# A DLRM tower in one kernel: where the transposes, the products and the weight preparation stand in a pass

## The chip, the core and the metric

One NeuronCore of one Trainium2 chip runs the whole program. The metric is the time of one execution on the device in microseconds (us). TensorE multiplies, VectorE and ScalarE copy and convert, GpSimd issues the gathers (indirect DMAs), and SP issues most other DMAs from one queue, in order.

## What is computed

For each of 2048 samples, 26 embedding rows of 128 values are looked up and stacked with the dense row. All pairwise dot products of the 27 vectors (351 per sample) and the dense row go through a three-layer perceptron.

```python
e = jnp.stack([tbl_0[ids[:, 0]], ..., tbl_25[ids[:, 25]]], axis=1)
T = jnp.concatenate([r_dense[:, None, :], e], axis=1)      # 2048 x 27 x 128
Z = jnp.einsum('bnd,bmd->bnm', T, T)
z = Z[:, iu0, iu1]                                         # n < m
h = jnp.concatenate([z, r_dense], axis=1)
h = jnp.maximum(h @ W_top1 + b_top1, 0.0)                  # 479 x 512
h = jnp.maximum(h @ W_top2 + b_top2, 0.0)                  # 512 x 256
y = h @ W_top3
```

## The kernel before

The samples are worked in eight passes of 256, each of two tiles of 128. Ten of the small tables (1000 rows) stay in SBUF; their rows are fetched by TensorE, as a product of the table with a one-hot matrix that VectorE makes from the ids (`look_up`, L710; one-hot L460). The table is held as a high and a low part in fp32r, so each lookup is 16 matmuls of 256 columns. The other 16 tables stay in DRAM; GpSimd gathers their rows sample by sample (L408, 32 gathers per pass), and TensorE transposes them and the dense row (`turn`, L699; 17 transposes per tile in five groups g = 0 to 4). ScalarE copies the results of both into `xt` (L573 for a lookup, L562 for a group of transposes).

`products` (L724) multiplies each pair of samples with itself, in four units per tile, into the banks `zps`; unit u goes to bank u % 2. VectorE takes the even units and ScalarE the odd ones into `zb` (`take_z`, L446). The pair terms then go through DRAM: SP writes `bounce` (L237, eight DMAs) and reads its diagonals back into `zs` (L245, 15 DMAs), one pass behind. ScalarE rounds `zs` to `zs_hi` (L611, after lookup 7), VectorE forms `zs_lo` (L488), and the perceptron of the pass before runs inside this pass: layer 1 in two halves (L730 to L732, waits for `zs_lo`), layer 2 (the same lines) and layer 3 (L762).

Lookups, transposes and layers share four PSUM banks `ring` in a fixed order (`FILLS`); a fill waits until the one four before it has been taken. The order on each engine is written out by hand in its `one_pass`. On TensorE a steady pass is: transposes g0, g1 of tile 0, lookup 0, g2, g3, lookup 1, g4, lookups 2 to 9, layer 1 first half, products (0,0), (0,1), layer 1 second half, products (0,2), (0,3), layer 2, the five groups of tile 1, layer 3, products (1,0) to (1,3).

On SP, `next_tile(i, k)` waits until tile k of pass i is transposed, and loads the indices (L264) and the dense rows (L268) of the same tile of pass i + 1. GpSimd needs these indices before it can gather for that tile. The ids of the lookups (`ids_wide`, L281) are loaded on the same queue.

Pass 0 is special. The ten tables come in as `PIECES` through four stages in `zs` and `zb`; ScalarE writes the high part (L616) and copies the raw values to the `zps` banks in two halves (L620), and VectorE forms the low part (L496). `w2` and `w1` follow as pieces 10 to 12. The first products of pass 0 need the `zps` banks and so wait for the last piece (`piece_lo`, 2 * 13).

Of the kernel before, what the change touches and what calls it, by code (L numbers as in the profile page):

```python
# [53 lines left out]
def dlrm_tower(nc, dense, ids, ids_rows, tables, w1, w2, b2, w3, out):  # L54
# [67 lines left out]
    with ExitStack() as ctx:  # L122
# [34 lines left out]
        zps = [psum(f"zps{e}", [P, UNIT, HALF]) for e in range(2)]  # L157

# [11 lines left out]
        PIECES = [("table", t) for t in range(NT)] + [("w2", 0)] + [("w1", c) for c in range(0, C1, WPC)]  # L170
# [10 lines left out]
        stage_loaded = [sem(f"stage_loaded{h}") for h in range(len(stage))]  # L181
        piece_hi = sem("piece_hi")
# [79 lines left out]
        def _(sp):  # L262
# [21 lines left out]

            load_idx(0, 0)
            load_ids_wide(0, 0)
            sp.wait_ge(stage_zero, len(stage))
            for n, (kind, x) in enumerate(PIECES):
# [3 lines left out]
                if kind == "table":  # L292
                    rows = tables[TABLED[x]]
                    sp.dma_start(to[:, 0:FULL * P], rows[0:FULL * P, :].rearrange("(p c) d -> p (c d)", c=FULL)
                                 ).then_inc(loaded, 16)
                    if ROWS[x] > FULL * P:
                        sp.dma_start(to[0:ROWS[x] - FULL * P, FULL * P:], rows[FULL * P:ROWS[x], :]
                                     ).then_inc(loaded, 16)
                elif kind == "w2":
                    sp.dma_start(to.rearrange("p (c o) -> p c o", o=H2), w2.rearrange("(c p) o -> p c o", p=P)  # L300
                                 ).then_inc(loaded, 16)
                else:
                    sp.dma_start(to.rearrange("p (c o) -> p c o", o=H1), w1[:, x:x + WPC, :]
                                 ).then_inc(loaded, 16)
# [11 lines left out]

            sp.dma_start(w3s[:], w3).then_inc(small_loaded, 16)
# [23 lines left out]
            def next_tile(i, k):  # L341

                sp.wait_ge(ring_full, fill_number(i, ("turn", k, TG - 1)) + 1)
                sp.sem_inc(sp_passed, 1)
                load_tile(i + 1, k)

            def one_pass(i):
# [30 lines left out]
        def piece_dmas(kind, x):  # L378
            return 2 if kind == "table" and ROWS[x] % P else 1
# [10 lines left out]
        def piece_split(kind, x):  # L390
            if kind == "table":
                return [table[:, x, h, :, :].rearrange("p c d -> p (c d)") for h in range(2)]
            if kind == "w2":
                return [w[:, :, :].rearrange("p c o -> p (c o)") for w in (w2_hi, w2_lo)]
            return [w[:, x:x + WPC, :].rearrange("p c o -> p (c o)") for w in (w1_hi, w1_lo)]
# [56 lines left out]
        def _(dve):  # L452
# [38 lines left out]
            def piece_to_lo(n):  # L491
                hi, lo = piece_split(*PIECES[n])
                dve.wait_ge(piece_hi, n + 1)
                for e in range(2):
                    dve.wait_ge(piece_raw, 2 * n + e + 1)
                    nc.vector.tensor_tensor(lo[:, half_piece(e)], raw_half(e), hi[:, half_piece(e)].bitcast(F32),  # L496
                                            ALU.subtract).then_inc(piece_lo, 1)

            def one_pass(i, mlp, last):
# [4 lines left out]
                if i_is(i, 0):  # L504
                    for n in range(NT, len(PIECES)):
                        piece_to_lo(n)

                    dve.wait_ge(piece_raw, 2 * len(PIECES))
# [9 lines left out]
                if not last:  # L518
                    make_onehot(i + 1, 1)
# [3 lines left out]
                if not last:  # L523
                    make_onehot(i + 1, 2)
# [347 lines left out]
```

## Time and profile before

| | us |
|---|---|
| median of 3 runs | 378.08 |
| lowest, highest | 377.18, 378.94 |
| the profiled execution | 377.81 |
| its span on the core | 375.7 |

The profile is of the one execution of 377.81 us. Times in the rows count from the start of its span. A row of a timeline gives the start, the duration of the instructions merged in it, engine and line, output and input with shapes, how many there are (x), and in brackets how long the engine stood idle before and what released it. An fp32 matmul shows as two in these counts. PE is TensorE, DVE is VectorE, ACT is ScalarE, POOL is GpSimd, SPq is SP's DMA queue.

### The profile page before, as it was taken

What the parts mean: (1) busy time and instruction counts of PE and PEld (TensorE: products, weight loads), DVE (VectorE), ACT (ScalarE), POOL (GpSimd) and SP (SyncE); (2) the same over time, 40 slices, a digit from 0 to 9 for tenths busy, and PEclk for the clock granted to TensorE, in tenths of its full rate; (3) what the DMA queues carried; (4) which work ended last, traced back from release to release, by engine and by line L of the source; (5) the groups of instructions that cost most, each with busy time, mean ns of one, the idle gap of its engine ahead of it and who ended that gap; (6) DMA issues with size and microseconds to landing.
All of it is one profiled execution on the core that took longest, in us unless ns stands there. A gap on an engine that the chain in (4) does not pass through costs nothing.

```text
span 375.7 us, 10741 instructions
## 1 busy us (share of the span) xinstructions
PE 332.5 (88%) x4208; PEld 317.3 (84%) x4208; DVE 236.9 (63%) x184; ACT 165.5 (44%) x280; POOL 249.0 (66%) x270
## 2 busy tenths in 40 slices
PE   0767776899999999999999999999999999998665
PEld 0766665899899998999899989999899989988564
DVE  4699885497349761987359744987189635932120
ACT  3679853242543425442453344342644255343212
POOL 5777777777777777777777776777677777701200
PEclk9989989899999999999999999999999999999969
DMA  6997846454276523666256427673276737502300
GB/s 153 319 295 234 147 108 153 132 127 103 59 166 167 103 80 82 205 126 102 71 198 142 111 57 139 181 106 88 75 205 129 105 71 183 133 12 60 98 1 1
DMA packets 42336, 47.23 MB, mean 126 GB/s; under 512 B 21100, under 2 KB 34948, under 8 KB 42318
## 3 DMA queue, kind: packets, MB, share of 16 engines
q1 hardware_dynamic: 33918, 29.89, 35.0%
q0 software_dynamic: 8384, 17.09, 16.4%
q8 instruction: 12, 0.20, 0.2%
q14 instruction: 6, 0.05, 0.0%
q10 hardware_dynamic: 16, 0.01, 0.0%
HBM read 38.09 MB, written 8.86 MB: 125 GB/s over the span
## 4 chain that ended last, share of the span: by engine, by line
PE 73%; POOL 11%; issue 6%; DMA 4%; ACT 4%; SPq 2%; DVE 1%; POOLq 0%
PE ring L710 36%; PE zps L724 13%; POOL emb L408 11%; PE ring L699 7%; PE ring L730 6%; PE ring L731 5%; PE ring L732 5%; ACT xt L562 2%; DMA emb<-tbl,idx 2%; DMA bounce<-zb 1%; SPq L237 1%; SPq L245 1%; DMA idx<-ids 0%; DMA zs<-bounce 0%; DVE zs_lo L488 0%
## 5 line engine op out<-in xcount | busy, mean ns | idle before, releaser
L408 POOL DMA_INDIRECT emb<-tbl,idx x256 | 244.5, 955 | 82.2 <-issue 76.7
L460 DVE TENSOR_TENSOR onehot<-ids_wide,row_of 128x2048 fp32r<-128x2048 int32 x80 | 179.6, 2281 | 41.0 <-PE ring L710 35.8
L710 PE MATMUL ring<-onehot,table 128*128 128x256 f32 (+1 forms) x1280 | 164.3, 290 | 19.4 <-DVE table L496 11.4
L710 PEld LDWEIGHTS ring<-onehot,table 128*128 128x128 f32 (+1 forms) x1280 | 159.9, 196 | 20.8 <-issue 11.8
L573 ACT COPY xt<-ring 128x256 f32<-128x256 f32 x80 | 55.2, 690 | 78.6 <-PE ring L710 77.4
L724 PEld LDWEIGHTS zps<-xt 128*54 128x54 f32 x2048 | 55.2, 132 | 11.3 <-issue 5.7
L724 PE MATMUL zps<-xt 128*54 128x54 f32 x2048 | 58.7, 217 | 5.3 <-ACT xt L562 3.7
L446 DVE COPY zb<-zps 118x432 f32<-118x432 f32 x32 | 19.3, 603 | 44.7 <-PE zps L724 44.7
L562 ACT COPY xt<-ring 128x512 f32<-128x512 f32 (+1 forms) x80 | 44.7, 643 | 6.2 <-PE ring L699 5.8
L699 PE MATMUL ring<-ident,emb 128*128 128x128 f32 x272 | 36.7, 278 | 6.8 <-DMA emb<-tbl,idx 6.5
L730 PE MATMUL ring<-zs_hi,w_hi 117*128 117x256 f32 (+2 forms) x128 | 38.1, 297 | 4.7 <-DVE zs_lo L488 4.7
L699 PEld LDWEIGHTS ring<-ident,emb 128*128 128x128 f32 x272 | 30.6, 141 | 8.8 <-issue 5.0
L731 PE MATMUL ring<-zs_lo,w_hi 117*128 117x256 f32 (+2 forms) x128 | 37.1, 290 | 0.0
L732 PE MATMUL ring<-zs_hi,w_lo 117*128 117x256 f32 (+2 forms) x128 | 36.7, 287 | 0.0
L446 ACT COPY zb<-zps 118x432 f32<-118x432 f32 x32 | 16.6, 520 | 43.9 <-PE zps L724 40.4
L730 PEld LDWEIGHTS ring<-zs_hi,w_hi 117*128 117x128 f32 (+2 forms) x128 | 25.2, 197 | 5.7 <-issue 5.2
L470 DVE SCALAR_TENSOR_TENSOR h_lo<-ring,h_hi 128x512 fp32r<-128x512 f32 x16 | 11.1, 692 | 29.3 <-ACT h_hi L579 29.3
L579 ACT ACTIVATE h_hi<-ring 128x512 fp32r<-128x512 f32 x16 | 9.6, 598 | 41.9 <-PE ring L732 41.9
L732 PEld LDWEIGHTS ring<-zs_hi,w_lo 117*128 117x128 f32 (+2 forms) x128 | 25.4, 198 | 0.0
L731 PEld LDWEIGHTS ring<-zs_lo,w_hi 117*128 117x128 f32 (+2 forms) x128 | 25.3, 198 | 0.0
L730 PE MATMUL ring<-h_hi,w_hi 128*128 128x256 f32 x64 | 18.7, 292 | 1.6 <-DVE h_lo L470 1.6
L731 PE MATMUL ring<-h_lo,w_hi 128*128 128x256 f32 x64 | 17.9, 279 | 0.0
(34 smaller groups left out, 151.1 us busy)
## 6 DMA issues: line engine op xcount, KB each, us to landing
ids_wide<-ids_rows SPq DMA_DIRECT2D x80, 128.0 KB, 5.1
bounce<-zb SPq DMA_DIRECT2D x32, 182.2 KB
emb<-tbl,idx POOLq DMA_INDIRECT x256, 4.3
zb<-tbl SPq DMA_DIRECT2D x7, 448.0 KB
bounce<-zb SPq DMA_DIRECT2D x30, 87.8 KB
zs<-bounce SPq DMA_DIRECT2D x84, 27.0 KB
zs<-tbl SPq DMA_DIRECT2D x3, 448.0 KB
emb<-dense SPq DMA_DIRECT2D x16, 64.0 KB
```

What stands on the lines that cost most here:

```text
L408: pool.indirect_dma_start(emb[:, k, x, :], None, tables[f], bass.IndirectOffsetOnAxis(ap=idx[:, k, f:f + 1].bitcast(U32), axis=0),).then_i ...
L446: last = copy(zb[0:ZROWS, :, s0:s0 + UNIT], zps[e][0:ZROWS, :, 0:COLS].rearrange("p g m -> p m g"))
L460: nc.vector.tensor_tensor(onehot[:, t % BUFS, :, :], ids_wide[:, t % SLOTS, :].unsqueeze(1).to_broadcast([P, TC, NS]), row_of[:].unsqueeze ...
L470: nc.vector.scalar_tensor_tensor(out=h1_lo[:, 2 * x:2 * x + 2, :].rearrange("p o s -> p (o s)"), in0=ring[bank(i, ("l1", x))][:], scalar=0 ...
L562: nc.scalar.copy(xt[:, k, :, fs[0]:fs[-1] + 1], ring[bank(i, what)][:, 0:len(fs) * P].rearrange("p (f s) -> p s f", f=len(fs))).then_inc(r ...
L573: nc.scalar.copy(xt[:, :, :, NG + t], ring[bank(i, what)][:, 0:NS].rearrange("p (k s) -> p k s", k=TILES)).then_inc(ring_taken, 1)
L699: last = nc.tensor.transpose(ps[:, x * P:(x + 1) * P], emb[:, k, f, :], ident[:])
L710: last = nc.tensor.matmul(ps[:, 0:NS], table[0:kk, t, h, c, :], onehot[0:kk, t % BUFS, c, :], start=(c == 0 and h == 0), stop=(c == TC - 1 ...
L724: last = nc.tensor.matmul(zps[e][h * HALF:h * HALF + COLS, g, 0:COLS], pair, pair, start=True, stop=True)
L730: nc.tensor.matmul(ps, w_hi, x_hi, start=first, stop=False)
L731: nc.tensor.matmul(ps, w_hi, x_lo, start=False, stop=False)
L732: return nc.tensor.matmul(ps, w_lo, x_hi, start=False, stop=last_one)
```

## The change

Four things move; the arithmetic stays as it is.

1. In passes 1 to 7, the first tile's transposes stand after lookups 4 (g0, g1), 5 (g2, g3) and 6 (g4); no transpose stands ahead of lookup 0 any more.
2. The second tile's transposes stand between products (0,3) and layer 2, and layer 3 between products (1,1) and (1,2). ScalarE's order follows.
3. In SP's `one_pass`, `next_tile(i, 0)` stands behind the bounce reads instead of between the bounce writes and the ids loads.
4. In pass 0, the four units of products of tile 0 stand ahead of tile 1's transposes. The weights are no pieces any more: six pieces of 512 columns go through three homes (two halves of the `zs` stage and `h2`) and a PSUM bank of their own, `raw_bank`, and ScalarE's and VectorE's steps for them are strewn between the takes of z and the one-hots for pass 1. The first products wait for the ten tables only; layer 1 waits for the weights.

```diff
-    TURNS_AFTER = {0: (2, 3), 1: (4,)}
+    TURNS_AFTER = {4: (0, 1), 5: (2, 3), 6: (4,)}
...
-    OPEN = TURN0[:2] + LOOKS[:1] + TURN0[2:4] + LOOKS[1:2] + TURN0[4:]
+    OPEN = [what for t in range(NT) for what in LOOKS[t:t + 1] + [TURN0[g] for g in TURNS_AFTER.get(t, ())]]
...
-        "steady": OPEN + LOOKS[2:] + LAST[:3] + TURN1 + LAST[3:],
-        "last": OPEN + LOOKS[2:] + TURN1 + LAST,
+        "steady": OPEN + LAST[:2] + TURN1 + LAST[2:],
+        "last": OPEN + TURN1 + LAST,
...
+        raw_bank = psum("raw_bank", [P, STAGE // 2])
...
+        WEIGHTS = [("w1", c) for c in range(C1)] + [("w2", c) for c in range(0, O1, W2C)]
+        weight_stage = [stage[0][:, 0:HALF_STAGE], stage[0][:, HALF_STAGE:], h2[:, :, :].rearrange("p o s -> p (o s)")]
...
+            next_tile(0, 0)
+            for n in range(HOMES):
+                load_weight(n)
...
                 bounce_out(i - 1, WRITE)
-                next_tile(i, 0)
                 for t in range(SLOTS + BUFS, NT):
                     load_ids_wide(i, t)
                 bounce_in(i - 1, READ)
+                next_tile(i, 0)
...
-            next_tile(0, 0)
             for t in range(SLOTS):
                 load_ids_wide(1, t)
+            for n in range(HOMES, len(WEIGHTS)):
+                load_weight(n)
             next_tile(0, 1)
...
+            def weight_to_lo(n):
+                hi, lo = weight_split(*WEIGHTS[n])
+                dve.wait_ge(weight_raw, n + 1)
+                nc.vector.tensor_tensor(lo, raw_bank[:], hi.bitcast(F32), ALU.subtract).then_inc(weight_lo, 1)
...
+            def weight_to_hi(n):
+                raw = weight_stage[n % HOMES]
+                act.wait_ge(weight_loaded[n], 16)
+                nc.scalar.copy(weight_split(*WEIGHTS[n])[0], raw).then_inc(weight_hi, 1)
+                if n > 0:
+                    act.wait_ge(weight_lo, n)
+                act.wait_ge(weight_hi, n + 1)
+                nc.scalar.copy(raw_bank[:], raw).then_inc(weight_raw, 1)
...
             def layer1(i, x):
                 ps = open_bank(i, ("l1", x))
+                pe.wait_ge(weight_lo, len(WEIGHTS))
...
                 products(i, 0, 2)
                 products(i, 0, 3)
+                for g in range(TG):
+                    turn(i, 1, g)
                 if early:
                     layer(i, ("l2",))
-                if not i_is(i, 0):
-                    for g in range(TG):
-                        turn(i, 1, g)
+
+                pe.wait_ge(ring_taken, fill_number(i, ("turn", 1, TG - 1)) + 1)
+                products(i, 1, 0)
+                products(i, 1, 1)
                 if early:
                     layer(i, ("l3",))
-
-                pe.wait_ge(ring_taken, fill_number(i, ("turn", 1, TG - 1)) + 1)
-                for u in range(UNITS):
-                    products(i, 1, u)
+                products(i, 1, 2)
+                products(i, 1, 3)
```

The places as they stand on the engines follow; a row is a line of the kernel, the operation, output and input, the shape and how many stand in a row.

TensorE, pass 0, before: lookups 0 to 4, tile 0's transposes, lookups 5 to 9, then 16 of tile 1's transposes ahead of the products of two units.
```order
L710 MATMUL ring<-onehot,table 128x256 x80
L699 MATMUL ring<-ident,emb 128x128 x17
L710 MATMUL ring<-onehot,table 128x256 x80
L699 MATMUL ring<-ident,emb 128x128 x16
L724 MATMUL zps<-xt 54x54 x32
L699 MATMUL ring<-ident,emb 128x128
L724 MATMUL zps<-xt 54x54 x96
```

TensorE, pass 0, after (L756 is the lookup, L745 the transpose, L770 the products).
```order
L756 MATMUL ring<-onehot,table 128x256 x80
L745 MATMUL ring<-ident,emb 128x128 x17
L756 MATMUL ring<-onehot,table 128x256 x80
L770 MATMUL zps<-xt 54x54 x64
L745 MATMUL ring<-ident,emb 128x128 x17
L770 MATMUL zps<-xt 54x54 x64
```
All of tile 1's transposes now stand between the products of the two tiles.

TensorE, the end of a steady pass, before: the last group of transposes, layer 3, the products of the second tile.
```order
L699 MATMUL ring<-ident,emb 128x128
L688 REGISTER_ALU
L762 MATMUL ring<-h,w3s 1x256 x2
L811 REGISTER_ALU
L717 REGISTER_ALU
L724 MATMUL zps<-xt 54x54 x32
L717 REGISTER_ALU
L724 MATMUL zps<-xt 54x54 x32
```

TensorE, the same place after: the last matmuls of layer 2 (L776 to L778), then the products with layer 3 (L809) in their middle.
```order
L778 MATMUL ring<-h_hi,w_lo 128x256
L846 REGISTER_ALU
L763 REGISTER_ALU
L770 MATMUL zps<-xt 54x54 x32
L734 REGISTER_ALU
L807 REGISTER_ALU
L809 MATMUL ring<-h,w3s 1x256 x2
L763 REGISTER_ALU
L770 MATMUL zps<-xt 54x54 x32
```
The transposes are gone from here; they stand ahead of layer 2.

VectorE, the end of pass 0, before: the last table piece, the one-hot of lookup 9, the weights, the fill with ones, then one-hots for pass 1 (L460) and takes of z (L446).
```order
L496 TENSOR_TENSOR table<-zps,table 128x512 x2
L460 TENSOR_TENSOR onehot<-ids_wide,row_of 128x2048
L496 TENSOR_TENSOR w_lo<-zps,w_hi 128x512 x6
L509 MEMSET zs 128x256
L460 TENSOR_TENSOR onehot<-ids_wide,row_of 128x2048
L446 COPY zb<-zps 118x54x8
L460 TENSOR_TENSOR onehot<-ids_wide,row_of 128x2048
L446 COPY zb<-zps 118x54x8
L460 TENSOR_TENSOR onehot<-ids_wide,row_of 128x2048
L446 COPY zb<-zps 118x54x8
L481 COPY zs<-xt 128x4x32 x2
L446 COPY zb<-zps 118x54x8
```

VectorE, the same place after, from the first take of z on (L482 one-hot, L524 weight, L468 take of z, L503 dense copy).
```order
L468 COPY zb<-zps 118x54x8
L524 TENSOR_TENSOR w_lo<-raw_bank,w_hi 128x512
L482 TENSOR_TENSOR onehot<-ids_wide,row_of 128x2048
L468 COPY zb<-zps 118x54x8
L524 TENSOR_TENSOR w_lo<-raw_bank,w_hi 128x512
L482 TENSOR_TENSOR onehot<-ids_wide,row_of 128x2048
L524 TENSOR_TENSOR w_lo<-raw_bank,w_hi 128x512
L468 COPY zb<-zps 118x54x8
L524 TENSOR_TENSOR w_lo<-raw_bank,w_hi 128x512 x2
L557 MEMSET zs 128x256
L503 COPY zs<-xt 128x4x32 x2
L468 COPY zb<-zps 118x54x8
```
The weights stand between the takes of z, and two of them and the fill stand between the third take and the last.

## Rows read from the trace of the kernel before

**Rows 1.** The page, busy us, share of the span and instructions, TensorE's row.
```profile
PE 332.5 (88%) x4208; PEld 317.3 (84%) x4208; DVE 236.9 (63%) x184; ACT 165.5 (44%) x280; POOL 249.0 (66%) x270
```

**Rows 2.** The page, the chain that ended last, shares of the span by engine.
```profile
PE 73%; POOL 11%; issue 6%; DMA 4%; ACT 4%; SPq 2%; DVE 1%; POOLq 0%
```

**Rows 3.** Timeline of TensorE, pass 2 (start, us, instruction, idle before).
```profile
106.31 1.09 PE L699 MATMUL ring<-ident,emb 128*128 128x128 f32 x8
...
111.96 15.68 PE L710 MATMUL ring<-onehot,table 128*128 128x256 f32 x128
...
139.93 2.06 PE L699 MATMUL ring<-ident,emb 128*128 128x128 f32 x17
142.19 1.02 PE L762 MATMUL ring<-h,w3s 128*1 128x256 f32 x4 [0.20 <-ACT xt L562]
143.63 3.53 PE L724 MATMUL zps<-xt 128*54 128x54 f32 x128 [0.41 <-ACT xt L562]
147.18 1.09 PE L699 MATMUL ring<-ident,emb 128*128 128x128 f32 x8
```

**Rows 4.** Timeline of TensorE, passes 0 and 1.
```profile
36.84 2.14 PE L710 MATMUL ring<-onehot,table 128*128 128x256 f32 x16 [1.99 <-DVE onehot L460]
...
49.39 0.72 PE L699 MATMUL ring<-ident,emb 128*128 128x128 f32 x4 [2.31 <-DMA emb<-tbl,idx]
50.04 3.23 PE L724 MATMUL zps<-xt 128*54 128x54 f32 x64
...
67.33 1.09 PE L699 MATMUL ring<-ident,emb 128*128 128x128 f32 x4 [4.23 <-DMA emb<-tbl,idx]
...
86.58 0.28 PE L730 MATMUL ring<-zs_hi,w_hi 118*128 118x256 f32 x1
```

**Rows 5.** Stretch of 1 us: TensorE's busy time, granted clock, DMA share, GB/s.
```profile
50.00:51.00 1.00, 1.00 (x21) 0.50 0.33 78
```

**Rows 6.** Timeline of ScalarE, pass 0 and the last pass.
```profile
45.81 0.69 ACT L573 COPY xt<-ring 128x256 f32<-128x256 f32 x1 [0.46 <-PE ring L710]
...
47.23 1.11 ACT L620 COPY zps<-zs 128x512 f32<-128x512 f32 x2
...
337.24 2.58 ACT L562 COPY xt<-ring 128x512 f32<-128x512 f32 x5
```

**Rows 7.** Timeline of VectorE, pass 0.
```profile
47.94 1.29 DVE L496 TENSOR_TENSOR w_lo<-zps,w_hi 128x512 fp32r<-128x512 f32 x2 [1.79 <-ACT zps L620]
...
51.83 0.61 DVE L446 COPY zb<-zps 118x432 f32<-118x432 f32 x1
52.35 2.28 DVE L460 TENSOR_TENSOR onehot<-ids_wide,row_of 128x2048 fp32r<-128x2048 int32 x1
...
57.78 0.45 DVE L481 COPY zs<-xt 128x128 f32<-128x128 f32 x2
```

**Rows 8.** Timeline of SP's issues, passes 1 and 6.
```profile
60.40 6.94 SPq L237 DMA_DIRECT2D bounce<-zb  x8
...
270.81 6.01 SPq L237 DMA_DIRECT2D bounce<-zb  x8
...
281.00 5.59 SPq L245 DMA_DIRECT2D zs<-bounce  x15
```

**Rows 9.** Timeline of all engines, end of pass 6's lookups.
```profile
289.73 1.23 DVE L488 TENSOR_TENSOR zs_lo<-zs,zs_hi 128x1024 fp32r<-128x1024 f32 x1 [0.61 <-ACT zs_hi L611]
...
291.19 0.28 PE L730 MATMUL ring<-zs_hi,w_hi 118*128 118x256 f32 x1
```

**Rows 10.** GpSimd's timeline; then landing of index loads, and of gathers.
```profile
83.67 0.94 POOL L408 DMA_INDIRECT emb<-tbl,idx  x1 [0.30 <-issue]
...
327.24 0.95 POOL L408 DMA_INDIRECT emb<-tbl,idx  x1 [0.30 <-issue]
...
DMA to landing us min/median/max: 1.6/3.9/7.1
...
DMA to landing us min/median/max: 2.6/4.3/7.1
```

More of the change, by code:

```diff
@@ L181, in dlrm_tower @@
         stage_loaded = [sem(f"stage_loaded{h}") for h in range(len(stage))]
+        weight_loaded = [sem(f"weight_loaded{n}") for n in range(len(WEIGHTS))]
+        weight_hi = sem("weight_hi")
+        weight_raw = sem("weight_raw")
+        weight_lo = sem("weight_lo")
         piece_hi = sem("piece_hi")
@@ L291, in _ @@
                 loaded, to = stage_loaded[STAGE_OF[n]], stage[STAGE_OF[n]]
[L292 to L303, printed above, removed]
+                rows = tables[TABLED[x]]
+                sp.dma_start(to[:, 0:FULL * P], rows[0:FULL * P, :].rearrange("(p c) d -> p (c d)", c=FULL)
+                             ).then_inc(loaded, 16)
+                if ROWS[x] > FULL * P:
+                    sp.dma_start(to[0:ROWS[x] - FULL * P, FULL * P:], rows[FULL * P:ROWS[x], :]
                                  ).then_inc(loaded, 16)
@@ L315, in _, with load_weight @@
                     load_ids_wide(0, n - len(stage) + SLOTS)
+            def load_weight(n):
+                kind, c = WEIGHTS[n]
+                to = weight_stage[n % HOMES]
+                if n >= HOMES:
+                    sp.wait_ge(weight_raw, n - HOMES + 1)
+                elif n % HOMES < 2:
+                    sp.wait_ge(piece_raw, 2 * max(x for x in range(NT) if STAGE_OF[x] == 0) + 2)
+                if kind == "w2":
+                    sp.dma_start(to.rearrange("p (c o) -> p c o", o=H2),
+                                 w2[c * P:(c + W2C) * P, :].rearrange("(c p) o -> p c o", p=P)
+                                 ).then_inc(weight_loaded[n], 16)
+                else:
+                    sp.dma_start(to, w1[:, c, :]).then_inc(weight_loaded[n], 16)
+            next_tile(0, 0)
+            for n in range(HOMES):
+                load_weight(n)
             sp.dma_start(w3s[:], w3).then_inc(small_loaded, 16)
@@ L378, in piece_dmas @@
         def piece_dmas(kind, x):
-            return 2 if kind == "table" and ROWS[x] % P else 1
+            return 2 if ROWS[x] % P else 1
         def piece_loaded(n):
@@ L491, in piece_to_lo @@
             def piece_to_lo(n):
[L492 removed]
+                hi, lo = piece_split(n)
                 dve.wait_ge(piece_hi, n + 1)
@@ L504, in one_pass @@
                 if i_is(i, 0):
-                    for n in range(NT, len(PIECES)):
-                        piece_to_lo(n)
-                    dve.wait_ge(piece_raw, 2 * len(PIECES))
-                    nc.vector.memset(zs[:, 0, :], 1.0).then_inc(bias_step, 1)
-                    dve.wait_ge(bias_step, 1)
+                    weight_to_lo(0)
                 if not i_is(i, 0):
@@ L630, in one_pass @@
             def one_pass(i, mlp, last=False):
-                if not i_is(i, 0):
-                    take_turns(i, 0, range(2))
                 for t in range(NT):
@@ L774, in one_pass @@
             def one_pass(i, mlp, last):
-                if not i_is(i, 0):
-                    for g in range(2):
-                        turn(i, 0, g)
                 for t in range(NT):
@@ L788, in one_pass @@
                     layer(i, ("l1", 0))
-                if i_is(i, 0):
-                    for g in range(RING):
-                        turn(i, 1, g)
                 pe.wait_ge(ring_taken, fill_number(i, ("look", NT - 1)) + 1)
@@ L795, in one_pass @@
                 products(i, 0, 1)
-                if i_is(i, 0):
-                    for g in range(RING, TG):
-                        turn(i, 1, g)
                 if early:
```

58 lines of the change are left out of this document (38 added, 20 removed).

## The prediction

> **What bounds the kernel now.** Read the busy shares first: TensorE is busy 88% of the span of 375.7 us [rows 1]. The chain that ended last says the same, 73% of it on TensorE and 11% on GpSimd [rows 2]. Then TensorE's timeline. A steady pass runs from the first transposes at 106.31 to the next ones at 147.18, 40.87 us, and it is packed but for the place around layer 3: the second tile's transposes end, layer 3 waits 0.20 us, and the products wait 0.41 us more for ScalarE's copy of those transposes [rows 3]. GpSimd, the second engine to watch, issues a gather every 1.25 us (0.94 busy and 0.30 issue, 32 per pass), so 40.0 us per pass, close behind TensorE; its last one starts at 327.24 and one lands in 4.3 us in the median [rows 10]. So two clocks of almost one speed run beside each other, and what one gains is capped by the other.
>
> In the first two passes TensorE is not packed: it stands 2.31 us before 49.39 and 4.23 us before 67.33, both for gathers, and runs the products of 50.04 at half speed (64 in 3.23 us, against 128 in 3.53 us later) [rows 3, 4].
>
> **Steady passes.** No instruction is added or dropped there; they are moved. (1) The second tile's transposes now stand ahead of layer 2. ScalarE's five copies take 2.58 us [rows 6]; layer 2's 24 matmuls, one per 0.12 us, run 2.9 us and hide them. Products then start with no wait, and layer 3 stands behind two units of products (1.7 us), which hide layer 2's two activations. Layer 3's own four passes, 1.02 us, stay; from the end of the transposes (139.93 + 2.06, less 0.15 of drain: 141.85) to the products (143.63) it is 1.78 us, of which 1.08 is work. I take 0.70 us saved per pass (bounds 0.41, the one wait alone, and 0.80), six times (passes 1 to 6): **-4.2 us**. (2) The first tile's transposes move behind lookups 5 to 7: the same 17 transposes, 0.0. The cover on VectorE: a one-hot (2.28 us [rows 7]) waits for the lookup three before it. Eight lookups take 15.5 us (15.68 with the drain [rows 3]) and the 17 transposes among them 1.9, so VectorE has 17.4 us for seven one-hots of 2.28, 16.0. (3) On SP's queue the index and row load for the next first tile moves behind the 15 bounce reads. The reads then have two loads less ahead of them. The index load now starts 6.0 + 4.2 + 5.6 = 15.8 us after the bounce writes do [rows 8] and lands 1.6 to 7.1 us later [rows 10]; GpSimd, which wants it once per 40 us, asked for it at 83.67 in pass 1. Its price is rival (a). (4) Layer 1 waits for zs_lo, and in the pass of 270.81 us that came at 289.73 + 1.23 = 290.96, 0.23 us ahead of layer 1 at 291.19 [rows 8, 9]. The offset of both from the start of the pass does not change, so I add 0, and up to 0.5 per pass as a bound.
>
> **Pass 0 and the start of pass 1.** This is a new chain between ScalarE and VectorE, which I write out. Lookup 9 is taken at 45.81 + 0.69 = 46.5 [rows 6]; products (0,0) and (0,1) run to 48.3. ScalarE splits weight 0 by two passes of 512 columns (1.11 us for two, 1.25 with the wait between them) to 47.5; VectorE subtracts (1.29 us for two, so 0.65) to 48.2, makes a one-hot (2.28) to 50.4, and takes z (0.61) to 51.0 [rows 6, 7]. TensorE stands 2.7 us. Behind the 2.31 us wait of before the granted clock was 0.50 [rows 5], its lower level of 1.2 GHz, so I take the next two units at 1.6 us each, to 54.2. ScalarE takes z to 54.8, splits weight 2 to 56.0, takes the five transposes to 58.6. Products (1,0) and (1,1) run to 60.4; VectorE is free at 60.5 behind weight 3 and takes z to 61.1; the last two units end at 62.9. Here pass 1 starts its lookups, 3 us later than before, but they no longer wait 4.23 us for a gather.
>
> What counts is the last take of z, since bounce, split and layer 1 hang on it. VectorE still has weight 4 (62.9), weight 5 (64.25), the fill with ones, two dense copies (0.45) and the z: 65.6. From there: bounce writes 6.5 (between 6.94 and 6.01), their landing 4.2 (276.8 to 281.0), reads 5.6 (to 286.6), then 3.1 of landing and of ScalarE's split before VectorE's begins (289.73), and 1.25 for that [rows 8, 9]. Layer 1 of pass 1 starts at 65.7 + 20.7 = **86.4**, against 86.58 before [rows 4]: **-0.2 us**. Ten lookups (19.4) and 17 transposes (1.9) would be through at 84.2, so TensorE stands 2.2 us there. Bounds of this term: z 1.5 us earlier if the clock holds in pass 0 (-1.7), 1.5 later if it drops a second time before products (1,0) (+1.3).
>
> The last pass is unchanged in what it holds, and so is the tail. **Sum: 377.81 (the profiled execution, span 375.7) - 4.2 - 0.2 = 373.4 us.** That execution lies 0.27 us under the median of 378.08; I leave the difference out.
>
> **Rivals.**
> (a) *GpSimd becomes the bound.* SP reaches the index load for pass 2 at about 82.1, and GpSimd wants it at 83.67. Index loads landed in 3.9 us in the median [rows 10]. With 3.9 GpSimd starts at 86.0 and its last gather between 86.0 + 191 x 1.25 = 324.7 and 86.0 + (327.24 - 83.67) = 329.6, in the middle 327.2, landing 4.3 later at 331.5; TensorE wants it where ScalarE's last copies of before were halfway, at 338.4 - 4.4 = 334.0 (the five start at 337.24 [rows 6]), so 2.5 us are spare. With 7.1 for the index it lands at 334.7, and with 7.1 for the gather too (its longest) at 337.5: 374 to 377 us. The same limit caps any larger gain: TensorE can win only about 2.5 us more, 370.9. In the Trainium skill, "DMA: Bandwidth & Descriptors", section Queues, rings and completion order, a semaphore increment lands only after every earlier write of that DMA engine; by it the index is seen only when the 15 reads are down, which would take the low end of 1.6 us away and leave the sum as it is.
> (b) *Clock.* The stand of 2.2 us before layer 1 is nearly as long as that before 49.39. If the clock falls there, about 3.2 us run at half, as from 50.04 on [rows 4]: +1.6, 375.0. Together with the second drop in pass 0: 376.3. Against it: the stand of 1.99 us before 36.84 left the clock full (16 in 2.14 us) [rows 4].
> In the Trainium skill, "TensorE: Matmul & The Clock Gate", Part 1, the low clock is the default state, and it is activity that lifts it. The trace agrees in kind at 49.39 and not at 36.84; by the rule taken strictly, every stand of pass 0 above would end at the low clock, and the time would be the 376.3 (estimate).
> (c) *Clock holds in pass 0*: 371.9; the cap of (a) is not reached.
> (d) *The edit does not do what it says:* ScalarE's queue (transposes, layer 2's activations, z, layer 3) hands each wait on, products (1,2) wait as long as those of before did, and the 4.2 are not earned: 377.6.
> (e) *Slower:* the bounce chain. If writes, ids loads and reads, now closer together, land late by x in each pass, layer 1 waits x - 0.23. From x = 1.0 the gain of 4.4 is gone; at 1.5 the time is 373.4 + 6 x 1.27 = 381.0. Against it: SP has less ahead of the reads than before. For it: margins of 0.23 us.
>
> **How the numbers follow.** Forecast 373.4 with small shifts (372.3 to 375): 0.48. (c) and other earlier starts: 0.15. (a), 374 to 377: 0.10. (b): 0.12. (d): 0.07. (e): 0.08. The range reaches from the cap of (a), 370.9, to between (b) and (d), 377. A measurement of this kernel tells 0.5% (1.9 us) from no change: faster than 376.2 takes the forecast, (c), (a) and most of (b), 0.81; the same, (d), a little of (b) and of (e), 0.12; slower 0.07.
>
> **What would show it.** In the profile after: steady passes of 40.2 us instead of 40.9, no wait before layer 3 and products; products (0,2) starting about 51 at a granted clock of 0.50; bounce writes of pass 0 at about 65.7; layer 1 of pass 1 waiting for zs_lo near 86; GpSimd waiting about 2 us for an index near 84 to 86 and no more at the second tile; the last gather starting about 327. Wrong would be: steady passes over 40.5 us, layer 1 waiting for zs_lo in passes 2 to 6, TensorE waiting for a gather in the last pass, or bounce writes starting after 68.

## The result and the profile after

| | before | changed |
|---|---|---|
| median, us | 378.03 (6 runs) | 374.86 (6 runs) |
| lowest to highest | 377.18 to 380.61 | 371.22 to 376.43 |
| ratio, 95% interval | | 0.9898, 0.9865 to 0.993 |
| profiled execution, its span | 377.81, 375.7 | 371.22, 369.2 |

The change takes 3.2 us off the median. The profiled execution is the fastest of the six, so its trace shows the change at its best: 6.6 us below the profiled one of before. Where the other 3.6 us come and go is asked below. In two later comparisons the medians of the changed kernel were 371.30 and 373.39 us (ratios 0.9834, 0.9784 to 0.9884, and 0.9876, 0.9828 to 0.9925).

The page of the changed kernel: the span, the busy times, and the chain that ended last by engine.

```profile
span 369.2 us, 10750 instructions
...
PE 329.6 (89%) x4208; PEld 314.5 (85%) x4208; DVE 236.8 (64%) x184; ACT 166.8 (45%) x283; POOL 248.5 (67%) x270
...
PE 74%; ACT 8%; SPq 7%; DMA 5%; DVE 3%; issue 2%; DVEq 0%; ACTq 0%
```

Against [rows 1] and [rows 2]: TensorE is busy 2.9 us less and stands (waits idle) 3.6 us less, and GpSimd has left the chain altogether, where it had 11%. It was in the chain because the gathers up to those of the first tile of pass 1 were waited for.

TensorE's timeline of the changed kernel (start, duration, line, operation, in brackets the idle time before). L770 is the products, L745 the transposes, L776 layer 1's and layer 2's first term, L809 layer 3, L756 the lookups.

```profile
51.15 1.81 PE L770 MATMUL zps<-xt 128*54 128x54 f32 x64 [2.68 <-DVE zb L468]
...
57.27 1.81 PE L770 MATMUL zps<-xt 128*54 128x54 f32 x64 [1.57 <-ACT xt L595]
59.61 1.81 PE L770 MATMUL zps<-xt 128*54 128x54 f32 x64 [0.53 <-DVE zb L468]
61.35 8.90 PE L756 MATMUL ring<-onehot,table 128*128 128x256 f32 x72
...
84.15 0.36 PE L776 MATMUL ring<-zs_hi,w_hi 118*128 118x256 f32 x1 [1.01 <-DVE zs_lo L510]
...
133.98 2.08 PE L745 MATMUL ring<-ident,emb 128*128 128x128 f32 x17
...
139.12 1.81 PE L770 MATMUL zps<-xt 128*54 128x54 f32 x64
140.86 1.02 PE L809 MATMUL ring<-h,w3s 128*1 128x256 f32 x4
141.82 1.81 PE L770 MATMUL zps<-xt 128*54 128x54 f32 x64
143.56 8.66 PE L756 MATMUL ring<-onehot,table 128*128 128x256 f32 x70
```

Read it against [rows 3] and [rows 4]. In the steady pass the two brackets of before, 0.20 and 0.41 us, are gone: transposes, layer 2, products, layer 3, products follow each other without one. In pass 0 there is a stand, an idle time of TensorE, of 2.68 us before 51.15, one of 1.57 before 57.27 and one of 0.53 before 59.61; pass 1 starts at 61.35 and has no stand for a gather, but waits 1.01 us for zs_lo before layer 1.

The stretch from 51 to 53 us of the same kernel, TensorE alone (busy time, count, granted clock, DMA share, GB/s).

```profile
51.00:53.00 2.00, 1.85 (x65) 1.00 0.70 191
```

The clock is full here, where the prediction had it at half, as in [rows 5].

Timelines of the changed kernel's other engines: SP's bounce writes, reads and index load around pass 1; VectorE's last take of z in pass 0 and its zs_lo in pass 1; GpSimd's last gather.

```profile
64.42 6.09 SPq L247 DMA_DIRECT2D bounce<-zb  x8
...
74.03 5.59 SPq L255 DMA_DIRECT2D zs<-bounce  x15
79.73 0.36 SPq L274 DMA_DIRECT2D idx<-ids  x1
```

```profile
63.63 0.60 DVE L468 COPY zb<-zps 118x432 f32<-118x432 f32 x1
...
82.78 1.22 DVE L510 TENSOR_TENSOR zs_lo<-zs,zs_hi 128x1024 fp32r<-128x1024 f32 x1 [1.87 <-ACT zs_hi L644]
```

```profile
324.21 0.94 POOL L430 DMA_INDIRECT emb<-tbl,idx  x1 [0.30 <-issue]
```

The last z is taken at 63.63 + 0.60 = 64.23 and the writes follow at 64.42; zs_lo is there at 84.00, layer 1 at 84.15. The last gather starts at 324.21, 3.0 us earlier than in [rows 10].

### The profile page after: what moved, and what is told of

The parts are those of the page before. It is cut to its first block, busy times and chain, and to the rows that moved or that the text cites. A ratio compares the mean times of both kernels' runs of the same rounds, so it can differ in the third digit from the quotient of the medians.

```text
span 369.2 us, 10750 instructions
## 1 busy us (share of the span) xinstructions
PE 329.6 (89%) x4208; PEld 314.5 (85%) x4208; DVE 236.8 (64%) x184; ACT 166.8 (45%) x283; POOL 248.5 (67%) x270
## 4 chain that ended last, share of the span: by engine, by line
PE 74%; ACT 8%; SPq 7%; DMA 5%; DVE 3%; issue 2%; DVEq 0%; ACTq 0%
PE ring L756 34%; PE zps L770 14%; PE ring L776 6%; PE ring L745 6%; PE ring L777 5%; PE ring L778 5%; SPq L247 2%; SPq L255 2%; DMA bounce<-zb 2%; DMA zb<-tbl 2%; ACT xt L595 2%; PE ring L809 2%; ACT xt L606 1%; DVE onehot L482 1%; DMA zs<-bounce 1%
## 5 line engine op out<-in xcount | busy, mean ns | idle before, releaser
L482 DVE TENSOR_TENSOR onehot<-ids_wide,row_of 128x2048 fp32r<-128x2048 int32 x80 | 179.5, 2281 | 26.2 <-PE ring L756 16.7
L756 PE MATMUL ring<-onehot,table 128*128 128x256 f32 (+1 forms) x1280 | 165.1, 289 | 19.3 <-DVE table L518 11.1
L756 PEld LDWEIGHTS ring<-onehot,table 128*128 128x128 f32 (+1 forms) x1280 | 159.2, 195 | 21.2 <-issue 11.3
L606 ACT COPY xt<-ring 128x256 f32<-128x256 f32 x80 | 55.0, 690 | 82.1 <-PE ring L756 82.1
L770 PEld LDWEIGHTS zps<-xt 128*54 128x54 f32 x2048 | 53.8, 130 | 13.8 <-DVE zb L468 3.5
L770 PE MATMUL zps<-xt 128*54 128x54 f32 x2048 | 57.8, 214 | 7.5 <-DVE zb L468 3.2
L468 DVE COPY zb<-zps 118x432 f32<-118x432 f32 x32 | 19.3, 603 | 40.7 <-PE zps L770 39.0
L776 PE MATMUL ring<-zs_hi,w_hi 117*128 117x256 f32 (+2 forms) x128 | 38.0, 297 | 6.0 <-DVE zs_lo L510 6.0
L778 PE MATMUL ring<-zs_hi,w_lo 117*128 117x256 f32 (+2 forms) x128 | 36.7, 287 | 0.0
L745 PE MATMUL ring<-ident,emb 128*128 128x128 f32 x272 | 35.5, 275 | 0.5 <-ACT xt L595 0.5
L468 ACT COPY zb<-zps 118x432 f32<-118x432 f32 x32 | 16.6, 519 | 36.5 <-PE zps L770 33.6
L745 PEld LDWEIGHTS ring<-ident,emb 128*128 128x128 f32 x272 | 30.2, 140 | 1.5 <-ACT xt L595 0.7
L776 PEld LDWEIGHTS ring<-zs_hi,w_hi 117*128 117x128 f32 (+2 forms) x128 | 25.2, 197 | 7.0 <-issue 5.4
L778 PEld LDWEIGHTS ring<-zs_hi,w_lo 117*128 117x128 f32 (+2 forms) x128 | 25.3, 198 | 0.0
L510 DVE TENSOR_TENSOR zs_lo<-zs,zs_hi 128x1024 fp32r<-128x1024 f32 x8 | 9.8, 1230 | 19.6 <-ACT zs_hi L644 19.6
L776 PE MATMUL ring<-h_hi,w_hi 128*128 128x256 f32 x64 | 18.5, 289 | 2.1 <-DVE h_lo L492 1.6
```

The lines of the kernel that those rows point to most:

```text
L468: last = copy(zb[0:ZROWS, :, s0:s0 + UNIT], zps[e][0:ZROWS, :, 0:COLS].rearrange("p g m -> p m g"))
L482: nc.vector.tensor_tensor(onehot[:, t % BUFS, :, :], ids_wide[:, t % SLOTS, :].unsqueeze(1).to_broadcast([P, TC, NS]), row_of[:].unsqueeze ...
L606: nc.scalar.copy(xt[:, :, :, NG + t], ring[bank(i, what)][:, 0:NS].rearrange("p (k s) -> p k s", k=TILES)).then_inc(ring_taken, 1)
L745: last = nc.tensor.transpose(ps[:, x * P:(x + 1) * P], emb[:, k, f, :], ident[:])
L756: last = nc.tensor.matmul(ps[:, 0:NS], table[0:kk, t, h, c, :], onehot[0:kk, t % BUFS, c, :], start=(c == 0 and h == 0), stop=(c == TC - 1 ...
L770: last = nc.tensor.matmul(zps[e][h * HALF:h * HALF + COLS, g, 0:COLS], pair, pair, start=True, stop=True)
```

## Experiments

Two measures are used throughout. The first is how far layer 1 starts apart from one pass to the next, the period. The second is the time from ScalarE's take of lookup 9 in pass 0 to layer 1 of pass 1, the start-up; it leaves out how late the tables came, which differs between executions: the take of lookup 9 starts between 44.64 and 47.53 us in them. Before it was 86.58 - 45.81 = 40.77 us [rows 4, 6].

| kernel | median, us | ratio to before, 95% | start-up | periods, passes 1 to 6 |
|---|---|---|---|---|
| before | 378.03 to 378.36 | | 40.77 | 40.86 to 40.98 |
| steady_only | 373.85 | 0.9879 (0.9844 to 0.9915) | 40.38 | 40.27 to 40.39 |
| opening_only | 373.94 | 0.9897 (0.9865 to 0.9929) | 36.19 | 40.75 to 40.83, one 41.76 |
| pass0_only | 379.36 | 1.0035 (1.0007 to 1.0064) | 39.66 | 41.66, then 40.85 to 40.96 |
| steady_and_opening | 369.39 | 0.9769 (0.9717 to 0.982) | 34.87 | 40.12 to 40.36, one 40.87 |
| steady_opening_b (the same) | 369.96 | 0.9785 (0.9752 to 0.9819) | 34.87 | 40.12 to 40.14, one 40.79 |
| changed | 374.86 | 0.9898 (0.9865 to 0.993) | 38.20 | 40.12 to 40.31 |
| changed_again | 371.30 | 0.9834 (0.9784 to 0.9884) | 37.94 | 40.11 to 40.30 |
| changed_third | 373.39 | 0.9876 (0.9828 to 0.9925) | 39.20 | 41.23, then 40.12 to 40.22 |
| clock_filler | 373.65 | 0.9885 (0.9816 to 0.9953) | 38.14 | 40.14 to 40.30 |
| weights_late | 372.94 | 0.987 (0.9822 to 0.9917) | 37.99 | 40.11 to 40.54, one 41.13 |
| index_load_ahead | 418.73 | 1.107 (1.0988 to 1.1153) | | about 48 |
| short_layer2 | 366.53 | 0.9704 (0.9659 to 0.975) | | 39.22 to 39.31 |

### The steady passes alone

```diff
-        "steady": OPEN + LOOKS[2:] + LAST[:3] + TURN1 + LAST[3:],
+        "steady": OPEN + LOOKS[2:] + LAST[:2] + TURN1 + LAST[2:],
...
+                if not i_is(i, 0):
+                    for g in range(TG):
+                        turn(i, 1, g)
                 if early:
                     layer(i, ("l2",))
...
+                products(i, 1, 0)
+                products(i, 1, 1)
                 if early:
                     layer(i, ("l3",))
+                products(i, 1, 2)
+                products(i, 1, 3)
```

> The kernel before with one thing from the change: the second tile's transposes ahead of layer 2, and layer 3 between the second tile's products. My theory (steady passes go from 40.9 to 40.2 us because two waits vanish, 4.1 us over six passes): 373.7 us, passes 1 and later of 40.2 us, start of layer 1 in pass 1 unchanged near 86.6. Rival (the waits only move to ScalarE's queue, and the whole gain of the change comes from pass 0 and the opening): 377.6 us and passes of 40.9.

Measured: 373.85 us, 4.4 less than before on the same chip. TensorE's timeline of this kernel, end of pass 1.

```profile
95.47 2.08 PE L699 MATMUL ring<-ident,emb 128*128 128x128 f32 x17
...
100.51 1.81 PE L724 MATMUL zps<-xt 128*54 128x54 f32 x64
...
103.21 1.81 PE L724 MATMUL zps<-xt 128*54 128x54 f32 x64
...
105.07 1.09 PE L699 MATMUL ring<-ident,emb 128*128 128x128 f32 x8
```

In the kernel before, layer 2 stands ahead of these transposes. TensorE's timeline of before, the start of layer 2 in pass 2:

```profile
137.00 0.39 PE L730 MATMUL ring<-h_hi,w_hi 128*128 128x256 f32 x1
```

From the transposes to the next pass, layer 2 now between them, it is 105.07 - 95.47 = 9.60 us. Before, the same work took 147.18 - 137.00 = 10.18 us, from the start of layer 2 on [rows 3]. The difference is 0.58 us, about the two waits of 0.20 and 0.41; they are gone and nothing of them comes back on ScalarE. The periods say the same: 40.34 us on average against 40.92. The rival falls, but 0.58 is less than the 0.70 per pass that was expected of this edit.

### The opening alone

```diff
-    TURNS_AFTER = {0: (2, 3), 1: (4,)}
+    TURNS_AFTER = {4: (0, 1), 5: (2, 3), 6: (4,)}
...
                 bounce_out(i - 1, WRITE)
-                next_tile(i, 0)
                 for t in range(SLOTS + BUFS, NT):
                     load_ids_wide(i, t)
                 bounce_in(i - 1, READ)
+                next_tile(i, 0)
```

> The kernel before with one thing from the change: the first tile's transposes behind lookups 5 to 7, and with it SP's index load behind the bounce reads. My theory (the wait of 4.23 us for a gather at 63 us and the half clock behind it vanish, and the bounce reads are not held up by the index load, so layer 1 of pass 1 starts near 81.2 instead of 86.6): 372.4 us. Rival (the opening alone earns nothing, since the bounce chain holds layer 1 back as in the changed kernel): 377 us.

Measured: 373.94 us, 4.3 less than before. The start-up fell from 40.77 to 36.19 us. Timelines of this kernel: the first transposes of pass 1, with no stand before them; the start of its layer 1, without a wait; then SP's bounce writes and reads.

```profile
70.44 1.04 PE L697 MATMUL ring<-ident,emb 128*128 128x128 f32 x8
...
81.87 0.28 PE L728 MATMUL ring<-zs_hi,w_hi 118*128 118x256 f32 x1
```

```profile
61.49 6.03 SPq L237 DMA_DIRECT2D bounce<-zb  x8
...
70.94 5.59 SPq L245 DMA_DIRECT2D zs<-bounce  x15
```

The transposes come when the gathers are long down, the 4.23 us of [rows 4] vanish, and layer 1 starts at 81.87 (81.2 was expected). The median is 1.5 us above the 372.4 expected. In this profile one pass is 1 us longer than the others, since zs_lo came late there. The other passes are 40.78 us on average, 0.14 less than before: this edit shortens the steady passes as well.

### Pass 0 alone

The edit is the change without its two parts above: the weights in pieces of 512 through `raw_bank`, and tile 0's products ahead of tile 1's transposes, with the passes 1 to 7 of before.

> The changed kernel's pass 0 (weights staged elsewhere, products of tile 0 ahead of tile 1's transposes) with the passes 1 to 7 of before. My theory (pass 1 then still waits for the gather near 67.3, whatever pass 0 does): 377.8 us, within 0.7. Rival (pass 0 is where the change's start gains its 2.4 us): 375.4 us.

Measured: 379.36 us, a ratio of 1.0035 (1.0007 to 1.0064): no gain, rather 0.35% lost. TensorE's timeline of it, pass 0 and layer 1 of pass 1.

```profile
51.92 3.21 PE L772 MATMUL zps<-xt 128*54 128x54 f32 x64 [2.68 <-DVE zb L468]
...
86.37 0.36 PE L778 MATMUL ring<-zs_hi,w_hi 118*128 118x256 f32 x1 [0.94 <-DVE zs_lo L510]
...
128.03 0.36 PE L778 MATMUL ring<-zs_hi,w_hi 118*128 118x256 f32 x1 [0.55 <-DVE zs_lo L510]
```

The median lies 1.6 us above the expected 377.8, outside the 0.7 allowed for, and the expected cause did not come: pass 1 starts at 63.52, 3.9 us later than before, and has no stand for a gather in this profile. Layer 1 waits for zs_lo instead, 0.94 us in pass 1 and 0.55 in pass 2. The start-up is 39.66, 1.1 us shorter than before, but 0.8 us of it is lost again in the next pass (41.66 us). So what the changed kernel gains at its start does not come from pass 0 by itself.

### Both, without the new pass 0

> Both of the first two edits, with pass 0 as before. My theory (4.1 and 5.4 us add, and the last gather, landing near 328.5, is just early enough for the last transposes at 328.9): 368.5 us, so the changed kernel's pass 0 costs it about 3 us against this one. Rival 1 (GpSimd's gathers cap the sum): 370 us, with TensorE waiting for a gather in the last pass. Rival 2 (pass 0 of the change is needed for the gain): 374 us or more.

Measured: 369.39 us, ratio 0.9769 (0.9717 to 0.982). The start-up is 34.87 us, 3.1 less than the 37.94 of changed_again, whose clock was full in pass 0 as it was here. This is the fastest version with the whole computation, so it was run again beside the changed kernel:

> The changed kernel as it is, on the same chip and in the same rounds as the next two, since its median was 374.9 in one comparison and 371.3 in another. Expected: 373, a spread of some 5 us. By my theory the spread is in two places, the first 60 us (where the clock falls in some executions) and single passes in which layer 1 waits for zs_lo; the first is to be seen as a start of layer 1 in pass 1 off 84.2, the second as a pass longer than 40.2 us.

> Transposes moved in the steady passes and the opening, pass 0 as before. My theory (pass 0 of the change costs 2 to 3 us against this): 369.4, a ratio to the changed kernel of 0.990 to 0.995. Rival (both are alike and the differences so far came from the chips): the same time as changed_third within 0.5 us.

Measured in the same rounds: 373.39 us for the change (371.02 to 376.14) and 369.96 for the kernel without its pass 0 (369.08 to 371.69). The ranges barely overlap, and the quotient of the medians is 0.991. TensorE's timeline of steady_opening_b in pass 0.

```profile
48.67 1.81 PE L722 MATMUL zps<-xt 128*54 128x54 f32 x64
...
51.69 1.81 PE L722 MATMUL zps<-xt 128*54 128x54 f32 x64 [0.95 <-DVE zb L446]
54.49 1.81 PE L722 MATMUL zps<-xt 128*54 128x54 f32 x64 [0.99 <-DVE zb L446]
57.11 1.81 PE L722 MATMUL zps<-xt 128*54 128x54 f32 x64 [0.81 <-DVE zb L446]
58.85 9.86 PE L708 MATMUL ring<-onehot,table 128*128 128x256 f32 x80
```

Its stands between products are 0.95, 0.99 and 0.81 us, and it waits 1.66 us for a gather ahead of the first, 4.4 in all. The changed kernel has 2.68, 1.57 and 0.53, and 0.75 and 0.51 ahead of its first products and its last transpose, 6.0 in all. Pass 1 begins 58.85 - 45.12 = 13.7 us after the take of lookup 9, in changed_again 15.4 us after it (60.72 - 45.32). From there to layer 1 it is 21.1 us here, the lookups' and transposes' own length, and 22.5 there, 1.25 of it a wait for zs_lo. 1.7 and 1.4 make the 3.1 us. With the clock at half behind the stand it is about the same: 39.20 in changed_third against 36.19 in opening_only, 3.0 us.

### The weights behind the last take of z

```diff
+                    take_z(dve, nc.vector.tensor_copy, 0, i, 1, 2)
                     weight_to_lo(4)
                     weight_to_lo(5)
...
+                take_z(act, nc.scalar.copy, 1, i, 1, 3)
                 if i_is(i, 0):
                     weight_to_hi(4)
                     weight_to_hi(5)
-                take_z(act, nc.scalar.copy, 1, i, 1, 3)
```

> The changed kernel with the last two weight pieces of pass 0, the fill with ones and the dense copies behind the last takes of z, on ScalarE and VectorE. My theory (the last take of z starts the bounce chain, which layer 1 of pass 1 waits for): bounce writes start near 62.1 instead of 64.4, layer 1 of pass 1 waits for the lookups alone and starts 1.0 to 1.5 us earlier: 373.6. Rival (layer 1 of pass 1 is held by the lookups anyway): 374.9.

Measured: 372.94 us (372.38 to 374.22), and 371.30 (370.08 to 373.32) for its partner changed_again: nothing won. The writes did start at 61.50, 2.3 us earlier than the partner's 63.76, but layer 1 started no earlier: 83.33 against 83.26. Timelines of this kernel, TensorE's lookups of pass 1, and SP's writes.

```profile
67.69 4.37 PE L758 MATMUL ring<-onehot,table 128*128 128x256 f32 x32 [0.92 <-DVE onehot L482]
```

```profile
61.50 6.26 SPq L247 DMA_DIRECT2D bounce<-zb  x8
```

The one-hots of pass 1 now stand behind the weights on VectorE, and the lookups wait 0.92 us for them. My theory was right about the writes and wrong about the start of layer 1. The rival, that the lookups hold layer 1, is true of this kernel, where layer 1 starts without a wait, but not of its partner, where it waited 1.25 us for zs_lo: the lookups themselves had become later. In this start-up VectorE's queue feeds both the takes of z and the lookups, and here what one won the other lost.

### The clock in pass 0

```diff
+                if i_is(i, 0):
+                    ps = open_bank(i, ("turn", 1, 0))
+                    for n in range(20):
+                        nc.tensor.transpose(ps[:, n % 4 * P:(n % 4 + 1) * P], ident[:], ident[:])
                 products(i, 0, 2)
```

> The changed kernel as it is, as the partner of the next two on the same chip, and for a second profile of it. Its times so far spread from 371.2 to 376.4 us. Expected: a median of 374.9, and if the profile is of an execution above 373, either a granted clock of 0.50 at products (0,2) of pass 0 (my theory of the spread: the stand of 2.7 us meets the clock in some executions and not in others) or layer 1 of pass 1 starting late with the clock full (rival: the bounce chain's transfers differ).

> The changed kernel with 20 extra transposes of the identity on TensorE in the stand of 2.7 us before products (0,2) of pass 0, about 2.2 us of work that nobody reads. My theory (the clock falls in that stand in most executions and costs 1.5 us or more behind it): median 372.5, spread under 3 us, granted clock 1.00 throughout pass 0. Rival (the clock has no part, the spread is in the transfers): 374.9, with the spread as before. Slower, 375.5, if the filler itself delays products (0,2).

Measured: changed_again 371.30 us (370.08 to 373.32), where 374.9 was expected, and clock_filler 373.65 (371.34 to 375.82), where 372.5 was. The filler won nothing, and its spread was 4.5 us. Its profile shows why: TensorE's timeline first, then the granted clock in four stretches.

```profile
22.46 6.71 PE L756 MATMUL ring<-onehot,table 128*128 128x256 f32 x32 [3.83 <-DVE onehot L482]
...
52.17 1.81 PE L770 MATMUL zps<-xt 128*54 128x54 f32 x64 [0.34 <-DVE zb L468]
...
58.30 5.02 PE L770 MATMUL zps<-xt 128*54 128x54 f32 x128 [1.59 <-ACT xt L595]
```

```profile
25.00:26.00 1.00, 1.00 (x6) 0.50 0.85 223
41.00:42.00 1.00, 1.00 (x6) 0.50 1.02 244
52.00:53.00 1.00, 0.83 (x32) 1.00 0.47 122
60.00:61.00 1.00, 1.00 (x27) 0.50 0.45 100
```

At products (0,2) the clock is full, as was wanted, but in this execution it had been at its lower level (0.50, 1.2 GHz) twice before, in the lookups of 22 to 28 and of 39 to 45 us, which no filler stood by. And it fell again behind the next stand, of 1.59 us, where the profiles without the filler have it full: the four units of products of tile 1 take 4.95 us here (58.30 to 63.25), in changed 4.08 (57.27 to 61.35). The stand is not the only place where the clock falls, so this experiment does not tell how much of the spread that stand makes. The price of one fall there does show between two profiles of the same kernel. TensorE's timeline of changed_third, and the clock there:

```profile
49.84 3.18 PE L770 MATMUL zps<-xt 128*54 128x54 f32 x64 [2.68 <-DVE zb L468]
...
83.84 0.36 PE L776 MATMUL ring<-zs_hi,w_hi 118*128 118x256 f32 x1 [1.14 <-DVE zs_lo L510]
...
125.07 0.36 PE L776 MATMUL ring<-zs_hi,w_hi 118*128 118x256 f32 x1 [0.85 <-DVE zs_lo L510]
```

```profile
50.00:51.00 1.00, 1.00 (x24) 0.50 0.83 223
```

The stand is the same 2.68 us, the clock behind it 0.50, the products take 3.18 instead of 1.81 us, and the start-up is 39.20 instead of 37.94: 1.3 us. The second place of the spread is in the same rows: layer 1 of pass 2 waits 0.85 us for zs_lo, and the period is 41.23 instead of 40.3.

A third place is the tail. There TensorE stands about 5 us for zs_lo ahead of the last layer 1 (4.94 in changed, 5.08 in changed_third), and the clock is at 0.50 behind it. One stretch of TensorE, first of changed, then of changed_third:

```profile
358.00:359.00 1.00, 1.00 (x11) 1.00 0.00 0
...
358.00:359.00 1.00, 1.00 (x7) 0.50 0.00 0
```

In changed the clock is full again from 358 us, in changed_third from 361. From that layer 1 to its layer 2 it is 9.19 us in the one (353.47 to 362.66) and 10.07 in the other (354.16 to 364.23), 0.9 us more.

### The index load ahead of the reads

```diff
                 bounce_out(i - 1, WRITE)
+                next_tile(i, 0)
                 for t in range(SLOTS + BUFS, NT):
                     load_ids_wide(i, t)
                 bounce_in(i - 1, READ)
-                next_tile(i, 0)
```

> The changed kernel with SP's index and dense load of the next first tile back ahead of the ids loads and the bounce reads. With the first tile's transposes behind lookups 5 to 7 SP then holds the reads until about 17.6 us into each pass instead of 10.6. My theory: layer 1 waits about 6 us for zs_lo in each of seven passes: 415 us. Rival (SP's order is of no weight, the reads have slack): 375.

Measured: 418.73 us, where 415 was expected. The size was nearly right and the way it comes about was not. TensorE's and VectorE's timelines of pass 3:

```profile
184.42 6.19 PE L756 MATMUL ring<-onehot,table 128*128 128x256 f32 x32 [5.37 <-DVE onehot L482]
```

```profile
182.07 4.49 DVE L482 TENSOR_TENSOR onehot<-ids_wide,row_of 128x2048 fp32r<-128x2048 int32 x2 [7.18 <-DMA ids_wide<-ids_rows]
188.23 1.23 DVE L510 TENSOR_TENSOR zs_lo<-zs,zs_hi 128x1024 fp32r<-128x1024 f32 x1 [1.67 <-ACT zs_hi L644]
```

SP waits for the transposes behind lookup 6 and only then loads the ids of lookups 8 and 9. VectorE waits 7.18 us for them, TensorE 5.37 before lookup 8, and those lookups then run at half clock: 32 matmuls in 6.19 us, where 4.1 are usual. zs_lo (188.23) is late too, but layer 1 is not held by it: it comes behind the late lookups. So edit 1 without edit 3 costs 47 us against the changed kernel of the same rounds (371.30). Edit 3 without edit 1 was not run.

### Is there a cap by the gathers?

```diff
-                        last = split_product(ps[:, o * NS:(o + 1) * NS], w2_hi[:, c, cols], w2_lo[:, c, cols],
-                                             h1_hi[:, c, :], h1_lo[:, c, :], c == 0, c == O1 - 1)
+                        nc.tensor.matmul(ps[:, o * NS:(o + 1) * NS], w2_hi[:, c, cols], h1_hi[:, c, :],
+                                         start=c == 0, stop=False)
+                        last = nc.tensor.matmul(ps[:, o * NS:(o + 1) * NS], w2_hi[:, c, cols], h1_lo[:, c, :],
+                                                start=False, stop=c == O1 - 1)
```

> The kernel of steady_opening_b with the third term of layer 2 (high part of the activations times the low part of the weights, 8 of its 24 matmuls) left out, so its scores lack that term. That takes 0.96 us from TensorE in each of eight layers 2, two of them in the tail. If GpSimd caps the pipeline, as my rival (a) had it: TensorE waits for gathers in the last passes, and of 7.7 us only the tail's 1.9 and what is spare are earned: 366.5 to 367.5. If it does not cap: 361.7, passes of 39.2 us to the end.

Measured: 366.53 us beside 369.96. The passes are 39.2 us long, 0.9 less, to the end; but TensorE's timeline of the last pass has waits that no other kernel here has:

```profile
322.17 1.53 PE L697 MATMUL ring<-ident,emb 128*128 128x128 f32 x12
325.25 0.63 PE L697 MATMUL ring<-ident,emb 128*128 128x128 f32 x4 [1.55 <-DMA emb<-tbl,idx]
326.49 0.30 PE L697 MATMUL ring<-ident,emb 128*128 128x128 f32 x1 [0.62 <-DMA emb<-tbl,idx]
```

The last two groups wait 1.55 and 0.62 us for gathers. In this profile the start had lost 2.2 us (layer 1 of pass 1 at 82.22, not 79.99) to lookups at half clock; from the usual start the waits would be longer by as much. The cap is real: it stands about 1 us beyond the fastest kernel above. Of the 7.0 us taken away (0.87 in each of eight layers 2) 3.4 were earned, as the expectation with the cap had it. Not all of the rest is the cap's: the layer 2 of pass 6's samples runs in the tail ahead of the stand for zs_lo (5.91 us in steady_opening_b, 6.09 here), so shortening it earned nothing. The expectation had counted it as earned.

## Why the prediction was right, and where not

**The time.** 373.4 was forecast, with 370.9 to 377.0; the median was 374.86. The direction and the range hold, and so does the first term of the sum. The second term was a net of two parts that I had not separated, and it was too small in every profile of the changed kernel. That the forecast still lies within 1.5 us of the median is partly luck: the three profiled executions took 371.22, 370.08 and 372.61 us, all less than forecast, and what the untraced ones of the first comparison lost is not in the sum.

**Steady passes, -4.2 us: right in the sum, not in its parts.** The periods fell from an average of 40.92 to 40.20 us (layer 1 of passes 1 and 6 at 84.15 and 285.16, five periods), 0.72 each against 0.70 forecast, and 0.69 more between pass 6 and 7. But moving the second tile's transposes and layer 3 earns only 0.58 of it in steady_only; the two waits were 0.61, and the 0.70 had taken in more than them. The median of steady_only, 4.4 less, has 0.4 us of a shorter start-up in it. The copies are hidden behind layer 2 as said.

**The first tile's transposes behind the lookups, 0.0: mis-sized.** In the steady passes they earn 0.14 us each (opening_only). Of this 0.12 is to be seen where the products hand over to the next pass: 1.86 us with transposes next (103.21 to 105.07 in steady_only), 1.74 with lookups next (141.82 to 143.56 in changed). In pass 1 the wait was counted elsewhere. I noted that its lookups "no longer wait 4.23 us for a gather" and let the chain through pass 0 swallow it. opening_only shows that by itself the edit shortens the start-up by 4.6 us, with the clock at 0.50 in the products of pass 0 in both kernels. In both runs of steady_and_opening the clock was full there and it is 5.9 (34.87 against 40.77); no profile has the kernel before with a full clock there, so whether the 1.3 us between them count for the edit or for the clock is open.

**Pass 0 and the start of pass 1, -0.2 us: mis-sized.** In the profiled execution layer 1 of pass 1 started at 84.15 against 86.58, -2.4, outside the bounds of -1.7 to +1.3 given for this term. The step that failed is "I take the next two units at 1.6 us each": the clock was full behind the stand, as rival (c) had it, 371.9 forecast and 371.22 measured. z was taken at 64.23 (65.6 forecast), the writes issued in 6.09 us (6.5). So 1.4 us came from the clock and 1.0 from the bounce chain, 19.7 us from the writes' start to layer 1 where 20.7 was summed. In changed_third the clock was at half and the start-up 39.20, still 1.6 less than before; its bounce chain took 19.4 us. The stand itself was forecast at 2.7 and was 2.68 us.

Of the six profiles that have this stand without the filler, the clock was full behind it in three (changed, changed_again, weights_late) and at half in three (changed_third, pass0_only, index_load_ahead). So one value for the clock, full or half, cannot price this stand. In the Trainium skill, "TensorE: Matmul & The Clock Gate", Part 1, the low clock is the default state and activity lifts it. The prediction read this so that each such stand ends at the low clock, 376.3 (its estimate); the three profiles with a full clock disagree with that reading. The second half of rival (b), a fall at the stand before layer 1, did not come: that stand was 1.01 us in changed, with the clock full behind it.

**Index load and GpSimd, rival (a): the wait did not come, the cap is there.** SP issued the index load at 79.73 (82.1 forecast), and GpSimd lost no time that matters: its last gather started at 324.21 (327.2 forecast). The cap I put 2.5 us below the forecast. short_layer2 shows TensorE waiting behind it: its last gather starts at 323.87 and lets the last transpose of the tile start at 326.49, 2.6 us later, not the 4.3 I summed with. By that, steady_opening_b (323.97) could run it at 326.6 and runs it at 327.7, so 1.1 us were spare there.

**Rival (d)** fell with steady_only. **Rival (e)**, a late bounce chain: not in every pass, but in single ones. Behind pass 1, layer 1 waits for zs_lo in pass 2 of changed_third and of pass0_only and in one pass each of opening_only, both runs of steady_and_opening and weights_late, a wait of 0.25 to 0.9 us each time. A margin of 0.23 us as in [rows 9] is too small for that.

**What stays open.** The difference of 3.6 us between the profiled execution and the median of the first comparison is not traced execution by execution. Three places are shown that give 1.3, about 1 and 0.9 us: the products of pass 0, single late zs_lo, and the tail. A fourth is the lookups of 39 to 45 us, at half clock in four profiles (clock_filler, pass0_only, index_load_ahead, short_layer2) and at full clock in the others. How much each makes in a median was not separated.

## What to carry to other kernels

Price each edit of a change by itself, also where one covers another: here the new pass 0 gave back 3.1 us of the 5.9 by which the start-up had become shorter, and the net looked like a small gain; the kernel without it is 3.4 us faster than the change. Work that needs a slow producer belongs as late in the pass as the buffers allow, but look then at every load on the queue that waits for it: the same edit with the index load left in place costs 47 us against the change. Where two engines run at nearly one period (40.1 and 40.0 us), compute at the start at which instruction the second one will be waited for, since it caps all that is won on the first.

## What the runs showed of the hardware that was not expected

The granted clock behind one and the same stand of 2.68 us was 1.00 in three profiles and 0.50 in three, at a price of 1.3 us. Lookups between 22 and 31 us ran at half clock in every profile, for 3 to 7 us, those of 39 to 45 us in four profiles and not in the others. GpSimd's gathers kept their 1.25 us but for single ones (1.4 to 1.8 us busy instead of 0.94): the last one started between 323.9 and 324.4 us in eight profiles, those of changed, steady_opening_b and short_layer2 among them, though TensorE's passes differed by up to 1.1 us between these.
